# Three packed steps in place of six, and field copies issued ahead of the sums of a batched unit

### Which function is being tuned?

```python
e = jnp.stack([tbl_f[ids[:, f]] for f in range(40)], axis=1)     # 512 x 40 x 64
viW = jnp.einsum('bpd,pde->bpe', e[:, i_idx, :], W)              # W: 780 x 64 x 64
z = jnp.einsum('bpe,bpe->bp', viW, e[:, j_idx, :])               # 512 x 780
h = jnp.concatenate([z, dense_ctx], axis=1)                      # 512 x 796
h = jnp.maximum(h @ W_top1 + b_top1, 0.0)                        # 796 x 512
h = jnp.maximum(h @ W_top2 + b_top2, 0.0)                        # 512 x 256
y = h @ W_top3                                                   # 256 x 1
```

### Which lines change?

Six of the ten groups (k, None) share their step 0 two by two: k = 10 with 8, 6 with 4, 2 with 0. The shared step is four 64x64 matmuls, two of each group, on two opposite corners of the array (rows 0 to 63 with columns 64 to 127, rows 64 to 127 with columns 0 to 63), each corner used twice, once for each bank. Its product reads a new tile `mixed`, which SyncE fills by four transfers out of `E` for each of the three packed steps. The second group of each two keeps only its step 1, so its step 0, the product of it and the two summing matmuls over it are gone: 197 steps instead of 200. To lie in one couple, the two groups move behind the groups of the smaller k (couples 12, 22 and 36). `ADDED_COUPLES` has 17 and 29 in place of 16 and 26, still 19 couples. On ScalarE, the sums of batched units are now issued only after a couple's half and no longer right after a batched unit, so a field copy that follows a batched unit comes ahead of them.

```diff
+PACKED = ((10, 8), (6, 4), (2, 0))
+PACKED_WITH = dict(PACKED)
 def plan_groups():
-    groups = []
+    groups, due = [(KP - 4, None), (KP - 2, None)], []
     for k in reversed(range(KP)):
-        groups += [(k, M) for M in range(k // 2 + 1, QUADS - (WIDE // 4 if k in BATCHED else 0))]
-        if k % 2 == 0:
-            groups.append((k, None))
-    first = [(KP - 4, None), (KP - 2, None)]
-    return first + [g for g in groups if g not in first]
+        own = [(k, None)] if k % 2 == 0 and (k, None) not in groups and all(k not in two for two in PACKED) else []
+        due += [[(a, None), (b, None)] for a, b in PACKED if b == k]
+        for g in [(k, M) for M in range(k // 2 + 1, QUADS - (WIDE // 4 if k in BATCHED else 0))] + own:
+            groups.append(g)
+            if due and due[0][1][0] != k and len(groups) % 2 == 0:
+                groups += due.pop(0)
+        if due and len(groups) % 2 == 0:
+            groups += due.pop(0)
+    return groups
...
-ADDED_COUPLES = (14, 15, 16, 18, 19, 20, 21, 23, 24, 25, 26, 27, 28, 30, 31, 32, 33, 34, 35)
+ADDED_COUPLES = (14, 15, 17, 18, 19, 20, 21, 23, 24, 25, 27, 28, 29, 30, 31, 32, 33, 34, 35)
...
+def second_of(n):
+    k, M = GROUPS[n]
+    return PACKED_WITH.get(k) if M is None else None
+def steps_of(n):
+    k, M = GROUPS[n]
+    return (1,) if M is None and k in PACKED_WITH.values() else (0, 1)
...
+            def place_mixed(i):
+                a, b = PACKED[i]
+                if i > 0:
+                    sp.wait_ge(product_ready, FIRST_STEP["group", GROUPS.index((PACKED[i - 1][0], None))] + 1)
+                sp.wait_ge(e_copied, place(arrival(b)) + 1)
+                for bank, half, k in ((0, 0, b), (0, 1, a + 1), (1, 0, a), (1, 1, b + 1)):
+                    at = half * DIM
+                    sp.dma_start(mixed[at:at + DIM, bank, :], E[at:at + DIM, slot_of(k), :]).then_inc(mixed_placed, 16)
...
-                    while left and time >= SUM_COST:
+                    while left and time >= SUM_COST and kind == "group":
                         sum_batched(*left.pop(0))
                         time -= SUM_COST
...
+                if second_of(n) is not None:
+                    dve.wait_ge(mixed_placed, 64 * (PACKED.index((k, second_of(n))) + 1))
...
-                for s in range(2):
+                for s in steps_of(n):
...
+                    elif s == 0 and second_of(n) is not None:
+                        multiplier = mixed[:]
...
+                    b = second_of(n)
+                    if s == 0 and b is not None:
+                        for bank, half, of, col in ((0, 1, k + 1, DIM), (0, 0, b, DIM), (1, 1, b + 1, 0), (1, 0, k, 0)):
+                            at, to = (1 - half) * DIM, half * DIM
+                            last = pe.matmul(ps_t[to:to + DIM, step % STEPS, bank, :],
+                                             w_sb[at:at + DIM, m % W_RING, col:col + DIM],
+                                             E[at:at + DIM, slot_of(of), :], start=True, stop=True)
+                        last.then_inc(step_done, 1)
+                        continue
...
-                        if s == 1 and g in ADDED:
+                        if s == 1 and g in ADDED or s not in steps_of(g):
                             continue
```

More of the change, by code:

```diff
@@ L89, in pairs_of, with fields_of @@
     return [[k, k], [k, k]] if M is not None else [[k + 1, k], [k, k]]
+def second_of(n):
[4 more added lines that the diff above has]
+    return (1,) if M is None and k in PACKED_WITH.values() else (0, 1)
+def fields_of(n):
+    k, M = GROUPS[n]
+    if M is not None:
+        return [k]
+    b = second_of(n)
+    return [k, k + 1] if b is None else [k, k + 1, b, b + 1]
 def first_group(u):
@@ L137, with end_step @@
 UNITS = [(kind, at) for kind, at in order() if kind == "batched" or kind == "group" and at % 2 == 0]
[L138 to L142, removed]
+FIRST_STEP, UNIT_END, NS = {}, [], 0
+for kind, at in UNITS:
+    for part in (at,) if kind == "batched" else (at, at + 1):
+        FIRST_STEP[kind, part] = NS
+        NS += BLOCKS if kind == "batched" else len(steps_of(part))
+    UNIT_END.append(NS)
+def end_step(n):
+    return FIRST_STEP["group", n] + len(steps_of(n))
 def last_step(u):
     k = KP - 1 - u
-    return max([FIRST_STEP["group", n] + 1 for n in range(NG) for ks in pairs_of(n) if k in ks]
+    return max([end_step(n) - 1 for n in range(NG) if k in fields_of(n)]
                + [FIRST_STEP["batched", j] + 3 for j in range(NB) if BATCHED[j] == k])
@@ L202, in tower_kernel @@
         y_sb = sb("y_sb", [1, BATCH])
+        mixed = sb("mixed", [P, 2, BATCH])
         h1 = E[:, 0:H1 // P, :]
@@ L208, in tower_kernel @@
         ps_z = ps("ps_z", [P, BATCH])
-        free = [(BLOCKS * NU + s) % STEPS for s in range(STEPS)]
+        free = [(NS + s) % STEPS for s in range(STEPS)]
         h1_bank = [ps_e[:], ps_t[:, free[0], 0, :], ps_t[:, free[0], 1, :], ps_t[:, free[1], 0, :]]
@@ L239, in tower_kernel @@
         product_ready = sem("product_ready")
+        mixed_placed = sem("mixed_placed")
         halves_added = sem("halves_added")
@@ L301, in load_params @@
                 sp.dma_start(b2_sb[:], b2).then_inc(params_loaded, 16)
+            def place_mixed(i):
[6 more added lines that the diff above has]
+                    sp.dma_start(mixed[at:at + DIM, bank, :], E[at:at + DIM, slot_of(k), :]).then_inc(mixed_placed, 16)
             def load_weights(m):
                 if m >= W_RING:
-                    sp.wait_ge(step_done, BLOCKS * (m - W_RING + 1))
+                    sp.wait_ge(step_done, UNIT_END[m - W_RING])
                 sp.dma_start(w_sb[:, m % W_RING, :], w_units[m]).then_inc(w_loaded[m % W_RING], 16)
@@ L315, in _ @@
                         place_fields(sp, at)
+                    for i, (_, b) in enumerate(PACKED):
+                        if arrival(b) == at:
+                            place_mixed(i)
                 elif (kind, at) in UNITS and UNITS.index((kind, at)) + W_RING < NU:
@@ L345, in add_halves @@
             def add_halves(n):
-                pool.wait_ge(product_ready, FIRST_STEP["group", n] + 2)
+                pool.wait_ge(product_ready, end_step(n))
                 pool.tensor_tensor(prod[:, n % P_RING, 0, :, :], prod[:, n % P_RING, 0, :, :],
@@ L451, in multiply @@
                     dve.wait_ge(two_reduced, (n - P_RING) // 2 + 1)
+                if second_of(n) is not None:
+                    dve.wait_ge(mixed_placed, 64 * (PACKED.index((k, second_of(n))) + 1))
                 if M is None:
-                    dve.wait_ge(e_copied, max(place(arrival(k)), place(arrival(k + 1))) + 1)
+                    dve.wait_ge(e_copied, max(place(arrival(i)) for i in fields_of(n)) + 1)
                 elif k == 2 * M - 1:
@@ L463, in multiply @@
                         multiplier = E[:, slot_of(k + 1), None, :].to_broadcast([P, 2, BATCH])
-                    step = FIRST_STEP["group", n] + s
+                    step = FIRST_STEP["group", n] + s - steps_of(n)[0]
                     dve.wait_ge(step_done, step + 1)
@@ L532, in batched_products @@
             def batched_products(j):
-                k, m = BATCHED[j], UNITS.index(("batched", j))
+                k, m, first = BATCHED[j], UNITS.index(("batched", j)), FIRST_STEP["batched", j]
                 pe.wait_ge(w_loaded[m % W_RING], 16 * (m // W_RING + 1))
@@ L536, in batched_products @@
                 for b in range(BT):
-                    step = BLOCKS * m + b
+                    step = first + b
                     pe.wait_ge(product_ready, step - STEPS + 1)
@@ L545, in products @@
             def products(n):
-                m = FIRST_STEP["group", n] // BLOCKS
+                m, k = UNITS.index(("group", n - n % 2)), GROUPS[n][0]
                 if n % 2 == 0:
                     pe.wait_ge(w_loaded[m % W_RING], 16 * (m // W_RING + 1))
-                pe.wait_ge(e_copied, max(place(arrival(k)) for ks in pairs_of(n) for k in ks) + 1)
-                for s in range(2):
-                    step = FIRST_STEP["group", n] + s
+                pe.wait_ge(e_copied, max(place(arrival(i)) for i in fields_of(n)) + 1)
+                for s in steps_of(n):
+                    step = FIRST_STEP["group", n] + s - steps_of(n)[0]
                     if step == STEPS - 1:
@@ L566, in reduce_two @@
                 for g in (n, n + 1):
-                    pe.wait_ge(product_ready, FIRST_STEP["group", g] + 2)
+                    pe.wait_ge(product_ready, end_step(g))
                     if g in ADDED:
@@ L580, in reduce_two @@
                             last = pe.matmul(ps_z[to:to + 32, :], ones, prod[:, g % P_RING, s, j, :],
-                                             start=(q == 0 and s == 0),
+                                             start=(q == 0 and s == steps_of(g)[0]),
                                              stop=((q == PER_CHUNK // 2 - 1 or n == NG - 2)
@@ L622, in _ @@
             pe.wait_ge(z_copied, CHUNKS - 1)
```

(15 more changed lines are left out.)

### What did one profiled run look like?

One profiled execution on the slowest core, in us unless ns is written; L12 is line 12 of the kernel. 1 busy time (PEld: TensorE's weight loads), 2 busy tenths in 40 slices (PEclk: granted clock), 3 DMA queues, 4 the chain that ended last, 5 costly groups with the idle time before them and its releaser, 6 DMA issues.

```text
span 333.9 us, 5578 instructions
## 1 busy us (share of the span) xinstructions
PE 311.6 (93%) x1480; PEld 110.1 (33%) x1480; DVE 250.1 (75%) x252; ACT 218.9 (66%) x1696; POOL 227.8 (68%) x192
## 2 busy tenths in 40 slices
PE   0699879969999999999999999999999999999997
PEld 0133433333333323333333333332333333333442
DVE  2385858758889797898899899989999989920000
ACT  1001210195998788898997999899999999600042
POOL 6777777777777777778838898898897557900000
PEclk9999999979999999999999999999999999999999
DMA  6833435333343339532323232322211200000000
GB/s 165 244 123 86 124 88 122 92 87 64 117 121 90 99 86 349 118 105 70 91 64 102 58 85 84 85 65 79 81 53 45 63 1 2 1 0 2 0 0 0
DMA packets 17866, 27.67 MB, mean 83 GB/s; under 512 B 4901, under 2 KB 5029, under 8 KB 17834
## 3 DMA queue, kind: packets, MB, share of 16 engines
q1 hardware_dynamic: 12074, 21.00, 21.4%
q0 software_dynamic: 4608, 4.73, 6.9%
q10 hardware_dynamic: 1152, 1.57, 1.7%
HBM read 22.57 MB, written 0.00 MB: 68 GB/s over the span
## 4 chain that ended last, share of the span: by engine, by line
PE 76%; POOL 9%; issue 7%; DVE 5%; DMA 2%; ACT 1%; DVEq 0%
PE ps_t L558 35%; PE ps_z L580 15%; PE ps_t L541 13%; PE ps_t L606 6%; POOL wide_rows L340 5%; POOL rows L340 4%; DVE prod L466 4%; PE ps_e L520 3%; PE ps_t L642 2%; PE ps_e L606 2%; DMA rows<-in_tbl,ids_sb 1%; DVE batched L480 1%; DMA ids_sb<-in_ids_t 1%; PE ps_t L647 1%; DVE z L487 0%
## 5 line engine op out<-in xcount | busy, mean ns | idle before, releaser
L384 ACT ACTIVATE batched<-batched 128x64 f32<-128x64 f32 x832 | 198.7, 243 | 6.4 <-DVE batched L480 6.4
L466 DVE TENSOR_TENSOR prod<-ps_t,E 128x1024 f32<-128x1024 f32 x148 | 171.1, 1217 | 23.1 <-PE ps_t L558 22.9
L384 ACT ACTIVATION_READ_ACCUMULATOR batched<-batched 128x1 f32 x832 | 157.9, 190 | 0.0
L558 PE MATMUL ps_t<-E,w_sb 64*128 64x512 f32 x592 | 147.1, 621 | 5.0 <-issue 2.7
L340 POOL DMA_INDIRECT rows<-in_tbl,ids_sb x128 | 121.7, 951 | 38.4 <-issue 38.1
L347 POOL TENSOR_TENSOR prod<-prod 128x1024 f32<-128x1024 f32 x38 | 88.9, 2370 | 19.3 <-DVE prod L466 19.2
L558 PEld LDWEIGHTS ps_t<-E,w_sb 64*128 64x128 f32 x592 | 51.9, 188 | 89.3 <-issue 59.8
L480 DVE TENSOR_TENSOR batched<-ps_t,wide_rows 128x1024 f32<-128x1024 f32 x52 | 60.0, 1218 | 8.4 <-PE ps_t L541 7.5
L580 PE MATMUL ps_z<-prod,quads 128*32 128x512 f32 x360 | 52.6, 601 | 0.0
L368 ACT ACTIVATE E<-ps_e 128x512 f32<-128x512 f32 x18 | 10.7, 597 | 59.6 <-PE ps_e L520 38.0
L541 PE MATMUL ps_t<-w_sb,E 64*128 64x512 f32 x208 | 48.2, 602 | 0.0
(11 more groups left out here) (41 smaller groups left out, 60.5 us busy)
## 6 DMA issues: line engine op xcount, KB each, us to landing
w_sb<-in_w_units SPq DMA_DIRECT2D x50, 256.0 KB, 2.8
E<-E SPq DMA_DIRECT2D x48, 64.0 KB, 2.1
rows<-in_tbl,ids_sb POOLq DMA_INDIRECT x128
w_sb<-in_w SPq DMA_DIRECT2D x7, 256.0 KB
E<-E ACTq DMA_DIRECT2D x24, 64.0 KB, 2.1
prod<-in_ids_by_field SPq DMA_DIRECT2D x2, 512.0 KB, 9.1
prod<-in_tbl SPq DMA_DIRECT2D x3, 312.5 KB
w_sb<-in_w SPq DMA_DIRECT2D x1, 512.0 KB
```

Of the source, the lines that this page charges most:

```text
L384: last = act.activation(products, products, ACT.Copy, accum_out=zt[:, b, at:at + 1])
L466: dve.tensor_tensor(prod[:, n % P_RING, s, :, :], ps_t[:, step % STEPS, :, :], multiplier, ALU.mult).then_inc(product_ready, 1)
L558: last = pe.matmul(ps_t[:, step % STEPS, j, :], w_sb[at:at + DIM, m % W_RING, col:col + P], E[at:at + DIM, slot_of(pairs_of(n)[s][j]), :], ...
```

### What were the times without the change?

| | before |
|---|---|
| time, median of 3 runs | 336.04 us |
| time of the profiled execution | 335.7 us |
| its span | 333.9 us |
| mean granted TensorE clock | 0.995 |
| TensorE matmul busy | 311.6 us (93%) |
| VectorE busy | 250.1 us (75%) |
| ScalarE busy | 218.9 us (66%) |
| GpSimd busy | 227.8 us (68%) |

### What was expected?

TensorE was taken to carry the chain of waits from about 60 to 303 us, with VectorE nearly as loaded. Savings of 1.4 + 0.8 + 1.95 + 1.6 = 5.75 us gave 330.3 us, between 327.8 and 333.8 us.

### What happened to the run time?

Change in run time: +1.0%.

The changed kernel takes 339.37 us (median of 4 runs, 338.77 to 339.57) against 335.77 us before (334.09 to 336.38): ratio 1.010, 95% interval 1.007 to 1.013. It is 3.6 us slower; 330.3 us was forecast.

A forecast was written before the change was run, and what follows sets the result against it.

The forecast's parts named there:

- four savings: Summing matmuls 1.4 us, VectorE's products 0.8 us, the earlier copy on ScalarE 1.95 us, the clock 1.6 us; 5.75 us in all.
- The copy of field pair 7 ahead of the sums on ScalarE: After the first batched unit, TensorE's 2.75 us gap was to shrink to about 0.8 us of waiting, saving 1.95 us.
- the clock that this gives back: The 16 records after that gap took 5.40 instead of 3.63 us; 1.6 us of that 1.77 us was counted as regained.
- The summing matmuls: On TensorE's path, two of eight summing matmuls go per packed couple: a quarter of 1.85 us, 0.46 us each, 1.4 us.
- VectorE's three products: One 1.22 us product goes per packed couple, 3.65 us of VectorE; the ring of three steps lets 0.8 us through.
- The packed step as long as the two that it replaces: On TensorE, four 64x64 matmuls on opposite corners run as two rounds, so 1.8 us stays 1.8 us, saving nothing.
- The strongest way to the other side: Corners don't run side by side: 1.8 us more per packed step, 5.4 us; clock not regained, about 337.3 us; slower had 0.06.

### Why was the prediction wrong?

The kernel became 3.6 us slower (339.37 against 335.77 us) because the new order of groups makes TensorE ask for the rows of field pair 10 (numbered by arrival, k = 9) before GpSimd has gathered them. TensorE stood 2.60 us until 96.9 us, and the mean granted clock of the 5 us behind it was 0.70, which cost another 1.4 us (1.11 + 2.96 us where 0.66 + 1.99 us is usual). With a further 0.79 us of waiting for field pair 9 and the 0.6 us of the moved transposes this makes up nearly all of the 5.7 us that were lost between the second and the third batched unit; 2.4 us had been won ahead of it. Moving this one request forward in a kernel with nothing packed, but with the new order on ScalarE, gave 339.17 us (ratio to the kernel before 1.011), against 333.67 us (0.998) without the move; asking for field pair 10 after the third batched unit again, in the changed kernel, gave 336.82 us; and the changed kernel, freed of eight earlier gathers so that rows came 10 us sooner, took 333.39 us.

The forecast was 330.3 us, from four savings.

- *The copy of field pair 7 ahead of the sums on ScalarE, 1.95 us, and the clock that this gives back, 1.6 us.* This happened where it was forecast: the gap after the first batched unit fell from 2.75 to 0.73 us, the 16 records behind it from 5.40 to 3.70 us, and the distance to the next batched unit from 20.50 to 17.18 us. The failing step is that these 3.55 us were carried to the end, with nothing put down for the arrival of gathered rows. GpSimd gathers a field pair in 10 us (eight gathers, one each 1.25 us), and the rows of field pairs 8, 9 and 10 arrive near 77, 88 and 97 us whatever TensorE has won before. TensorE came earlier to each and waited. With the order on ScalarE changed alone the kernel took 333.67 us, ratio 0.998 with an interval that includes 1: of 3.7 us won in its trace (2.0 + 1.7 us) 1.7 us went into waits for rows and 2.0 us lived past the third batched unit, because there pair 10 was still asked for late.
- *What the forecast left out.* This is the second failing step: it put the regrouping at nothing. The order of field copies follows from the first group that needs a pair: with the group (k = 10, None) moved behind, the first group of k = 9 comes one place forward, and the transposes of pair 10, formerly after the third batched unit at 103.0 us, come before it. TensorE was ready for them at 94.3 us; the rows landed at 96.9 us. The diff says this, and the gathers at 1.25 us each were in the page before (0.95 us and 0.3 us of issue).
- *The summing matmuls, 0.46 us per packed couple, 1.4 us.* The size was wrong: it was 0. The matmuls did go (12 records instead of 16), and the sums took 1.84 us instead of 1.85 us; over 60 to 300 us the matmuls into `ps_z` were busy 50.79 us after and 50.83 us before. Each group sums into its own two blocks of 32 columns, and the four blocks run side by side. The group with both steps still puts two matmuls on each of its blocks, so the length is that of the fuller block and a quarter less work shortens nothing. Sums with one matmul on each block took 0.99 us.
- *VectorE's three products, 0.8 us of 3.65 us let through.* No such saving shows in the time. Busy time fell by 3.5 us, but the product ahead of which the four small matmuls run can only start after 1.86 us, and VectorE stood 4.4 us in all there. With packing and the new order of groups alone the time was 336.86 us, 2.0 us above the kernel before on the same chip (334.9 us), and from the fourth batched unit to the end it took 217.8 us against 218.3 us before: 0.5 us at most. The 2.0 us were lost ahead of that, in a wait of 1.23 us for field pair 10 and the moved transposes.
- *The packed step as long as the two that it replaces.* Right: 1.86 us for its eight records, where four ordinary steps, sixteen records, took 3.63 us. The strongest way to the other side, that the opposite corners don't run side by side, did not happen; the slower time came another way. The Trainium skill, "TensorEngine Tiling (Array Packing)", Tiling Modes, lists four independent 64x64 tiles. The trace agrees as far as it goes: two of the four were used, each twice, and they overlapped.

When packing and the new order on ScalarE meet, a smaller cost comes in: between the seventh and the eighth batched unit 20.71 us instead of 19.81 us. Alone, the new order has 19.81 us there and packing 19.71 us; with both and the rows early it is 20.70 us. In the chain ScalarE's sums stand there for 15.28 us on end, then VectorE's batched product waits for them. So the cost needs both parts; that ScalarE's lateness is its cause is read from the chain and was not isolated.

The first 0.96 us, before the first batched unit, does not add to the loss. In eight profiled executions that unit started between 62.84 and 65.11 us, at 62.84 to 64.79 us in kernels with nothing packed and 63.10 to 65.11 us in packed ones. A late start is taken up by shorter waits for the next rows: with the new order on ScalarE alone the first unit started at 63.03 us and in the changed kernel at 64.16 us, the second at 81.33 and 81.34 us. Only in the two latest starts, 64.79 and 65.11 us, was a wait for rows near 48 us (2.00 and 2.53 us) followed by slower matmuls. Why the rows of that field pair land at 47.9 us in the kernel before and 48.9 us in the changed one stays open. Where no later wait takes the start up, it limits how far single traces of these kernels can be compared, to some 2 us.

### What carries over to other kernels?

Here a gain on the engine that carries the chain lasted only until the next thing that arrives at its own pace: before crediting it, list when each later input lands and see how early the engine would come to it. When work is regrouped, print the order of everything that is derived from the groups, loads and copies as well, and look for what has moved forward. Matmuls that ran side by side on parts of the array cost what the fullest part cost (one on each block 0.99 us, two on some or on all of them 1.84 and 1.85 us), so count per part.

### What was not expected of the hardware?

- A stall of 2.60 us (TensorE busy 2.40 of the 5 us that hold it) was followed by a mean granted clock of 0.70 over 5 us, while a stall of 1.23 us at the same place, with packing and the new order of groups alone, was followed by matmuls of full speed (1.99 us for eight records). The longer wait cost half as much again.
- The length of a stall did not settle alone what followed. Near 48 us a stall of 2.28 us in the kernel before was followed by full speed (24 records in 5.85 us), and one of 2.00 us at the same place, in the kernel with field pair 10 asked for early and nothing packed, by slower matmuls (24 records in 6.95 us; mean granted clock 0.84 and 0.82 in the stretches from 45 to 50 and from 50 to 55 us).
- Summing a couple with six matmuls of 32 columns took as long as eight (1.84 and 1.85 us).
